# Attention and feed-forward on eight cores: first batch and last three batches written out in new orders on all queues

**Trace summary.** How to read it: one execution, slowest core, us unless ns; L and a number is a source line. 1 busy time by engine, 2 the same in 40 slices (tenths; PEclk the granted TensorE clock), 3 DMA queues, 4 the chain that set the end, 5 groups by cost and what they waited for, 6 DMA issues and landing times.

```text
span 384.2 us, 6364 instructions; the slowest of 8 cores (378.8 to 384.2 us)
## 1 busy us (share of the span) xinstructions
PE 338.7 (88%) x2172; PEld 265.6 (69%) x2172; DVE 278.4 (72%) x492; ACT 255.5 (67%) x591; POOL 156.8 (41%) x151
## 2 busy tenths in 40 slices
PE   0467589899999999999588699999999999999994
PEld 0255477687877777787466477777788887888873
DVE  3767758799797978698757968797667666565663
ACT  1804178888889798788568767565565685666662
POOL 8164434022040404021102225667665586656542
PEclk9996869999999999999889999999999999999999
DMA  7909286684919295696900000000000011000002
GB/s 198 295 27 131 49 122 99 99 123 68 149 40 128 54 126 69 91 159 145 112 0 3 2 0 2 1 0 2 0 1 2 0 55 56 0 0 3 0 0 109
DMA packets 17455, 24.19 MB, mean 63 GB/s; under 512 B 6416, under 2 KB 7440, under 8 KB 17296
## 3 DMA queue, kind: packets, MB, share of 16 engines
q1 hardware_dynamic: 17008, 23.14, 35.4%
q10 hardware_dynamic: 416, 0.66, 0.7%
HBM read 9.11 MB, written 2.10 MB: 29 GB/s over the span
## 4 chain that ended last, share of the span: by engine, by line
PE 76%; DVE 14%; ACT 3%; issue 3%; POOL 2%; DMA 1%; POOLq 0%; SPq 0%; DVEq 0%; ACTq 0%
PE et_ps L937 7%; PE et_ps L1573 7%; PE misc_a L926 7%; PE misc_b L926 7%; PE scores L1555 6%; PE scores L1556 6%; PE misc_c L926 6%; PE av_ps L1019 5%; PE misc_b L1573 3%; PE scores L997 3%; PE av_ps L1573 3%; PE misc_a L1555 3%; PE misc_a L1556 3%; PE misc_b L937 3%; DVE value L66 2%
## 5 line engine op out<-in xcount | busy, mean ns | idle before, releaser
L389 ACT ACTIVATE e<-scores,shift 128x128 f32<-128x128 f32 x256 | 73.8, 389 | 17.9 <-DVE shift L717 16.5
L1365 POOL TENSOR_TENSOR part<-part 128x512 f32<-128x512 f32 x43 | 56.4, 1313 | 20.1 <-DVE part L1484 20.1
L1484 DVE SCALAR_TENSOR_TENSOR part<-scores,gu_scale_columns,part 128x512 f32<-128x512 f32 x58 | 43.3, 749 | 27.4 <-ACT part L1423 25.8
L1423 ACT ACTIVATE part<-scores,gu_scale_columns 128x512 f32<-128x512 f32 x58 | 39.7, 686 | 26.4 <-PE scores L1556 26.4
L260 POOL TENSOR_TENSOR qr<-qr,sine_products 128x512 f32<-128x512 f32 x8 | 10.3, 1282 | 103.0 <-DVE sine_products L695 103.0
L717 DVE TENSOR_REDUCE shift<-scores 128x4 f32<-128x512 f32 x64 | 43.3, 682 | 11.5 <-PE scores L997 11.5
L1555 PE MATMUL scores<-zT,w_gu 128*128 128x512 f32 x116 | 46.6, 402 | 1.3 <-DVE part L1484 1.0
L398 ACT ACTIVATE et<-et_ps 128x512 f32<-128x512 f32 x64 | 40.0, 626 | 10.0 <-PE et_ps L937 8.5
L1556 PE MATMUL scores<-zT,w_gu 128*128 128x512 f32 x116 | 45.3, 390 | 0.0
L1372 POOL TENSOR_TENSOR h<-part,h 128x512 fp32r<-128x512 f32 x21 | 28.0, 1335 | 33.7 <-ACT h L1443 33.7
L937 PE MATMUL et_ps<-ident,e 128*128 128x128 f32 x256 | 41.4, 287 | 0.0
(11 more groups left out here) (140 smaller groups left out, 702.1 us busy)
## 6 DMA issues: line engine op xcount, KB each, us to landing
kstack<-kT SPq DMA_DIRECT2D x48, 128.0 KB, 4.6
qstack<-qT SPq DMA_DIRECT2D x24, 256.0 KB, 8.3
x_all<-in_x SPq DMA_DIRECT2D x8, 256.0 KB, 8.6
out<-x_all SPq DMA_DIRECT2D x8, 256.0 KB, 2.1
dn_scale<-in_L_ffn_down_scales SPq DMA_DIRECT2D x1, 1408.0 KB, 6.5
wq_raw<-in_L_xattn_Wq SPq DMA_DIRECT2D x1, 1024.0 KB, 11.0
wo_raw<-in_L_xattn_Wout SPq DMA_DIRECT2D x1, 1024.0 KB, 11.8
ctx<-in_ctx SPq DMA_DIRECT2D x7, 128.0 KB, 8.5
```

The source lines that it names most:

```text
L389: last = act.activation(b.e[u % 2][:, i * P:(i + 1) * P], S[u % 2][:, i * P:(i + 1) * P], ACT.Exp, bias=b.shift[u % 2][:, i:i + 1])
L1365: engine.tensor_tensor(x[:, :], x[:, :], b.part[kind][1][i % RING][:, :], ALU.add).then_inc(sem.up_added if kind else sem.gate_added, 1)
L1423: act.activation(part[:, :], bank[:, :], ACT.Copy, scale=scale).then_inc(sem.act_scaled, 1)
L1484: dve.scalar_tensor_tensor(out=part[:, :], in0=bank[:, :], scalar=scale, in1=part[:, :], op0=ALU.mult, op1=ALU.add).then_inc(sem.dve_scale ...
```

**Timings so far.**

- time, median of 3: 386.22 us
- profiled execution, its own time: 385.99 us
- its span, slowest core (7): 384.2 us
- spans of the other cores: 378.8 to 380.6 us
- TensorE (PE) busy: 338.7 us, 88%
- VectorE (DVE) busy: 278.4 us, 72%
- ScalarE (ACT) busy: 255.5 us, 67%
- GpSimd (POOL) busy: 156.8 us, 41%
- chain that ended last: PE 76%, DVE 14%, ACT 3%, issue 3%, POOL 2%, DMA 1%

**Task.**

```python
def xattn(x, ctx, pos_map, ctx_pos_map, Wq, Wkv, Wout, bout):
    q = (x @ Wq).reshape(b, n, 32, 16)
    k, v = jnp.split(ctx @ Wkv, 2, axis=-1)        # each reshaped to 32 heads of 16
    q = apply_axial_rope(q, pos_map)
    k = apply_axial_rope(k, ctx_pos_map)
    w = jax.nn.softmax(jnp.einsum('bqhd,bkhd->bhqk', q, k) * scale, axis=-1)
    return jnp.einsum('bhqk,bkhd->bqhd', w, v).reshape(b, n, 512) @ Wout + bout

def ffn(x, gate_up_packed, gate_up_scales, down_packed, down_scales):   # inner width 1408
    w_gu = dequant_fp4(gate_up_packed, gate_up_scales, 128)
    w_down = dequant_fp4(down_packed, down_scales, 128)
    gate, up = jnp.split(jnp.einsum('bsh,oh->bso', x, w_gu), 2, axis=-1)
    y = jnp.einsum('bsi,hi->bsh', jax.nn.silu(gate) * up, w_down)
    return y / jnp.sqrt(jnp.mean(y * y, axis=-1, keepdims=True) + 1e-6)

x = x + xattn(layernorm(x), ctx_1024, pos, pos, Wq, Wkv, Wout, bout)   # x: (64, 128, 512)
x = x + ffn(layernorm(x), ...)
```

**Patch.** The queues' instructions up to the end of batch 0's stage, and those from batch 5's stage to the end of feed-forward round 6, are written out in other orders; the loop remains for t = 1 to 4. The same arithmetic is done on the same tiles. In the prologue:

- the loads of context 0 and of the key weights go from ScalarE's queue to SyncE's, whose order is new;
- VectorE takes the statistics of batch 0 ahead of the angles of the sine tables;
- ScalarE makes the tables between the high parts of the key and of the query weights, and loads the exponential's table after the first query;
- GpSimd clears one of the two key stacks ahead of the first layer norm and the other later;
- TensorE cuts the query projections of batches 0 and 1 in halves with other work between them, and takes the exponentials' transposes of unit 0 right after the third scores.

At the other end, the four statistics of the feed-forward's layer norm stand one by one among the work of batch 5, its mean and variance, normalising and transposes later among batches 5, 6 and 7, and the down weights' steps and round 6 are placed singly. Waits for a bank's reader that stood in the loop are now in the transposes, one semaphore counts each statistic, and the first low part of the down weights also waits for the last query stack.

```diff
--- before.py
+++ after.py
@@ -33,7 +33,7 @@
 COPIES = 3
 PIECE = 4
 RING = 3
-WRITTEN = 6
+WRITTEN = 7
...
             load_x(0)
             sp.dma_start(tmp.pos[:, :, :], A_pos).then_inc(sem.pos_loaded, 16)
+            load_ctx(0)
+            sp.dma_start(tmp.wkv[:, :, 0:DIM], A_wkv[:, 0:DIM].rearrange("(k p) n -> p k n", p=P)).then_inc(
+                sem.wk_loaded, 16)
             sp.dma_start(tmp.wq[:, :, :], A_wq.rearrange("(k p) n -> p k n", p=P)).then_inc(sem.wq_loaded, 16)
-            load_x(1)
-            load_ctx(1)
             sp.dma_start(tmp.wkv[:, :, DIM:2 * DIM], A_wkv[:, DIM:2 * DIM].rearrange("(k p) n -> p k n", p=P)).then_inc(
                 sem.wv_loaded, 16)
+            load_piece(0)
+            load_ctx(1)
+            load_x(1)
+            sp.dma_start(tmp.wo[:, :, :], A_wo.rearrange("(k p) n -> p k n", p=P)).then_inc(sem.wo_loaded, 16)
+            spread_k(0)
+            spread_q(0)
+            load_x(4)
             load_x(2)
-            sp.dma_start(tmp.wo[:, :, :], A_wo.rearrange("(k p) n -> p k n", p=P)).then_inc(sem.wo_loaded, 16)
+            load_ctx(3)
+            load_piece(1)
             sp.dma_start(b.gu_scale[:, :, :], A_gus).then_inc(sem.gu_scale_loaded, 16)
-            load_piece(0)
-            load_piece(1)
             sp.dma_start(c.bout[:, :], A_bout.rearrange("(a n) -> a n", a=1).broadcast_to([P, DIM])).then_inc(
                 sem.bout_loaded, 16)
-            spread_k(0)
-            spread_q(0)
+            load_x(3)
             load_ctx(2)
-            load_x(3)
             spread_k(1)
             spread_q(1)
-            for t in range(tiles - 1):
-                if t + 3 < tiles:
-                    load_ctx(t + 3)
+            load_piece(2)
+            spread_q(2)
+            spread_k(2)
+            for t in range(1, 5):
+                load_ctx(t + 3)
                 if t + 4 < tiles:
                     load_x(t + 4)
                 load_piece(t + 2)
-                if t + 3 == tiles:
-
-                    sp.wait_ge(sem.q_done, tiles)
-                    sp.dma_start(tmp.dn_scale[:, :, :], A_dns.rearrange("(a g) o -> a g o", a=1).broadcast_to(
-                        [P, KI, DIM])).then_inc(sem.dn_scale_loaded, 16)
-                if t + 2 < tiles:
-                    spread_k(t + 2)
-                    spread_q(t + 2)
+                spread_k(t + 2)
+                spread_q(t + 2)
+            sp.wait_ge(sem.q_done, tiles)
+            sp.dma_start(tmp.dn_scale[:, :, :], A_dns.rearrange("(a g) o -> a g o", a=1).broadcast_to(
+                [P, KI, DIM])).then_inc(sem.dn_scale_loaded, 16)
+            spread_k(7)
+            load_piece(7)
+            load_piece(8)
+            spread_q(7)
 
...
             set_zeros(b.kstack[0])
-            set_zeros(b.kstack[1])
             rstd(0)
-
-            for i, (ready, src, hi, lo) in enumerate(V_PARTS):
-                pool.wait_ge(sem.w_hi, Q_DONE + i + 1)
-                pool.tensor_tensor(lo[:, 0], src[:, 0], hi[:, 0].bitcast(F32), ALU.subtract).then_inc(sem.wv_lo, 1)
+            set_values()
             rope_add_k(0)
             rstd(1)
             rope_add_q(0)
-
-            for v in b.v:
-                pool.memset(v[:, :, :], 0.0).then_inc(sem.v_zeroed, 1)
-            pool.wait_ge(sem.v_zeroed, 2)
-            for v in b.v:
-                pool.memset(v[:, :, HD:HD + 1], 1.0).then_inc(sem.v_ones, 1)
+            value_weight_low(0)
+            value_weight_low(1)
+            out_weight_low(0)
+            set_zeros(b.kstack[1])
+            out_weight_low(1)
+            out_weight_low(2)
+            rope_add_q(1)
+            out_weight_low(3)
+            rope_add_k(1)
             rstd(2)
+            rope_add_q(2)
             pool.wait_ge(sem.bout_loaded, 16)
             add_bias(0)
+            rope_add_k(2)
             add_bias(1)
-            rope_add_q(1)
-            rope_add_k(1)
-
-            for i, (ready, src, hi, lo) in enumerate(O_PARTS):
-                pool.wait_ge(sem.w_hi, V_DONE + i + 1)
-                pool.tensor_tensor(lo[:, 0], src[:, 0], hi[:, 0].bitcast(F32), ALU.subtract).then_inc(sem.wo_lo, 1)
-
-
-            for t in range(last - 1):
+            add_bias(2)
+            rstd(3)
+            for t in range(1, 5):
                 rope_add_q(t + 2)
-                if t + 3 < tiles:
-                    rstd(t + 3)
+                rstd(t + 3)
                 add_bias(t + 2)
                 rope_add_k(t + 2)
-
-
+            add_bias(7)
             norm.rstd(pool, 0)
+            rope_add_q(7)
+            rope_add_k(7)
             down_low(pool, 0)
...
-            act.dma_start(b.ctx[0][:, :], A_ctx[0]).then_inc(sem.ctx_loaded[0], 16)
-            act.dma_start(tmp.wkv[:, :, 0:DIM], A_wkv[:, 0:DIM].rearrange("(k p) n -> p k n", p=P)).then_inc(
-                sem.wk_loaded, 16)
-
-            act.wait_ge(sem.angles, 2)
-            sines, cosines = (x[:, :, :].unsqueeze(3).broadcast_to([P, tiles, HD // 2, HPT // 2])
-                              for x in (tmp.ang_s, tmp.ang_c))
-            act.activation(c.sin[:, :, 0, :, :], sines, ACT.Sin, scale=-1.0)
-            act.activation(c.sin[:, :, 1, :, :], sines, ACT.Sin)
-            act.activation(c.cos[:, :, 0, :, :], cosines, ACT.Sin)
-            act.activation(c.cos[:, :, 1, :, :], cosines, ACT.Sin).then_inc(sem.tables, 1)
-
-            act.wait_ge(sem.const_set, 3)
-            act.activation(c.unused[:, :], c.ln_eps[:, :], ACT.Exp)
             ctx_hi(0)
-            weight_high(K_PARTS)
+            weight_high(K_PARTS[0])
             x_hi(0)
-            weight_high(Q_PARTS, SOFTMAX_SCALE)
-            weight_high(V_PARTS)
+            weight_high(K_PARTS[1])
+            sine_tables()
+            weight_high(Q_PARTS[0], SOFTMAX_SCALE)
+            weight_high(Q_PARTS[1], SOFTMAX_SCALE)
+            weight_high(Q_PARTS[2], SOFTMAX_SCALE)
+            weight_high(Q_PARTS[3], SOFTMAX_SCALE)
+            weight_high(V_PARTS[0])
             k_hi(0)
+            weight_high(V_PARTS[1])
+            weight_high(O_PARTS[0])
+            weight_high(O_PARTS[1])
             q_hi(0)
+            exponential_table()
+            weight_high(O_PARTS[2])
+            x_hi(1)
             v_copy(0)
+            weight_high(O_PARTS[3])
             ctx_hi(1)
-            x_hi(1)
-            weight_high(O_PARTS)
-            act.wait_ge(sem.gu_scale_loaded, 16)
-            act.activation(c.gu_scale[:, :, :], b.gu_scale[:, :, :], ACT.Copy).then_inc(sem.gu_scale_copied, 1)
             exps(0, 0)
+            q_hi(1)
+            exps(0, 1)
             k_hi(1)
-            q_hi(1)
-
-
-            for t in range(last - 1):
+            gu_copy(0, MC)
+            exps(0, 2)
+            et_copy(0, 0)
+            v_copy(1)
+            x_hi(2)
+            exps(0, 3)
+            et_copy(0, 1)
+            exps(0, 4)
+            gu_copy(1, MA)
+            et_copy(0, 2)
+            exps(0, 5)
+            ctx_hi(2)
+            et_copy(0, 3)
+            gate_up_scales()
+            et_copy(0, 4)
...
-            angles()
             stats(0)
             mean_variance(0)
             normalise(0)
+            angles()
             ctx_lo(0)
-            weight_low(K_PARTS, 0)
             x_lo(0)
-            scaled_query_low()
-            dve.wait_ge(sem.tables, 1)
+            key_weight_low(0)
+            key_weight_low(1)
+            query_weight_low(0)
+            query_weight_low(1)
+            query_weight_low(2)
+            query_weight_low(3)
             rope_k(0)
             stats(1)
             mean_variance(1)
+            unpack(0, (0,))
             rope_q(0)
             k_lo(0)
             normalise(1)
+            unpack(0, (1,))
             q_lo(0)
+            x_lo(1)
+            unpack(0, (2, 3))
             ctx_lo(1)
+            rope_q(1)
+            maxima(0, 0)
+            rope_k(1)
+            maxima(0, 1)
+            q_lo(1)
+            maxima(0, 2)
             stats(2)
             mean_variance(2)
-            x_lo(1)
-            unpack(0, (0, 1, 2))
-            rope_q(1)
-            unpack(0, (3,))
-            rope_k(1)
-            maxima(0, 0)
-            maxima(0, 1)
             k_lo(1)
-            q_lo(1)
             normalise(2)
-            maxima(0, 2)
             stats(3)
             mean_variance(3)
-
-
-            for t in range(last - 1):
+            maxima(0, 3)
+            x_lo(2)
+            maxima(0, 4)
+            unpack(1, (0,))
+            maxima(0, 5)
+            unpack(1, (1,))
+            rope_q(2)
+            ctx_lo(2)
+            maxima(0, 6)
+            maxima(0, 7)
+            rope_k(2)
+            unpack(1, (2, 3))
+            maxima(1, 0)
+            maxima(1, 1)
+            q_lo(2)
+            k_lo(2)
+            maxima(1, 2)
+            normalise(3)
+            stats(4)
+            mean_variance(4)
+
...
-            residual(last - 3)
```

(373 more changed lines are left out.)

303 lines of the change are left out of this document (138 added, 165 removed).

**Predicted.** TensorE was taken to bound the kernel wherever the pipeline is full. 386.2 less 7 (prologue) and 8 (end of attention) gave 371.2 us, shaded to 372.5, range 365 to 381.

**Outcome.** Change in run time: -5.1%.

The changed kernel takes 366.59 us (median of 4; 366.33 to 366.73) against 386.2 before: ratio 0.9491, 95% interval 0.9468 to 0.9514, so 19.6 us or 5.1% less. (The 386.2 leaves out two executions, of 415.7 and 424.2 us, that fell in a slower state which some executions of every kernel show.) The slowest core's span is 364.7 us; the spans lie between 362.5 and 364.7 us, where before one core stood at 384.2 and the others at 378.8 to 380.6.

A forecast was written before the change was run, and what follows sets the result against it.

The forecast's parts named there:

- both terms: The forecast's two gains: 7 us in the prologue and 8 us at the end of attention.
- TensorE bounds the full pipeline: From 60 to 180 us TensorE is busy 117.8 of 120 us; gains come only from the stretches before and after.
- The end of attention gives 8 us: 180 to 240 us: spreading statistics over batch 5 saves 6 of 10.5 us idle, plus 2 us of clock.
- The clock should fall less after a shorter pause: From 180 to 240 us, mean clock 0.91: a shorter pause should lower it less, worth 2 us.
- The prologue gives 7 us: First 60 us: statistics first and half projections bring first exponentials near 39.5 us, not 45.6; 7 of 26.2 us idle.
- The way to the other side: New queue-head waits keep the prologue's 26.2 us idle; about 10 us more in batches 5 to 7: 396 us; chance 0.05.
- The sum: Whole kernel: 386.2 - 7 - 8 = 371.2 us, shaded to 372.5 since a fixed order fails at its slowest member.

**Why the direction and the range were right, and both terms were off.**

The main cause of the gain: at the end of attention, VectorE's queue was badly spread. First it had the feed-forward norm's statistics in a row while TensorE waited for their result, then it was busy only 5.7 and 6.9 of 10 us in two slices of time, and then 9.9 of 10 with the unpacking of the first whole down piece among batch 7's maxima, while TensorE waited again; the granted clock fell as well. Some 2.2 of these 9.9 us were one unpacking instruction that took 2.57 us, not 0.40, beside GpSimd's work. The new orders level VectorE's work and take that step out of GpSimd's way. With the end of the change alone the kernel took 370.0 us against 386.1, which is 16.0 of the 19.6 us. TensorE's busy time from 180 to 240 us rose from 49.5 us at a mean clock of 0.91 to 58.4 at 1.00. Two parts were undone alone in the new kernel: the early statistics (4.5 us lost) and the early unpacking (7.5 us lost). That is 12.0 of the 16.0; the rest, with TensorE's own new order, was not measured by itself.

- **TensorE bounds the full pipeline, and gains can only come from two stretches with holes, the first 60 us and 180 to 240 us.** Right. With the same 2172 matmuls the rest of the run is the same: on one core 16.7 of 17.8 us were gained before the first feed-forward product, and the rounds behind it kept all of that.
- **The end of attention gives 8 us: 6 of TensorE's 10.5 us idle from 180 to 240 us, and 2 of the clock.** The mechanism held for the statistics, the size failed: 16.0 us. The step that failed was to let 4.5 us of the idle time stand and to name only the spreading of the statistics as what would close it. Moving only the statistics early in the old kernel gave 6.1 us, and undoing only that in the new one cost 4.5. The second part, waits of 1.4 and 1.0 us for exponentials, 0.4 for the divided values and 1.4 for the unpacked piece within about 8 us, stood where VectorE unpacked among the maxima; putting only that unpacking back late in the new kernel cost 7.5 us. In the end nearly all the 10.5 us went: 1.6 idle was left from 180 to 240 us. And the clock was worth more than 2 us: 49.5 us of busy time at a mean of 0.91 holds an estimated 49.5 x 0.09 = 4.5 us of slower running, all of it given back (clock 1.00).
- **The clock should fall less after a shorter pause.** Right only in that the dip went when the pauses went: in the old kernel the stretch behind the wait of 3.9 us had 0.74 over 10 us on the slowest core, the changed kernel 1.00 there, and with the first whole down piece unpacked late 0.69. The length of the longest pause did not set the size: with the statistics put back late a pause of 2.6 us went with 0.83 over 10 us, and after the same 3.9 us the 20 us from 180 to 200 had 0.88 and 0.95 on core 0, but 0.92 and 0.74 on core 7. The Trainium skill says in "TensorE: Matmul & The Clock Gate", section "What's actually happening", that the throttled state is the default and activity releases it. The traces agree: the low clocks (0.74, 0.69) stand at or right behind TensorE's pauses of 3.9 and 4.4 us. With the statistics alone moved early, 0.66 stands behind 10 us in which TensorE was busy only 6.9, in pauses of 1.4 us and less.
- **The prologue gives 7 us of TensorE's 26.2 us idle in the first 60.** Too much: the new prologue alone gave 4.5 us, and the first exponentials came at 41.3 us on the slowest core, not 39.5. Batch 0's statistics did move up, by 6.6 us. The 45.6 us that the forecast started from was also one late core's; the others stood at 42.1 to 43.6. The step that failed was to take VectorE's durations as fixed. With GpSimd clearing tiles and making weight parts beside it, normalising took 2.04 us where 0.55 is usual, and one unpacking instruction of 0.63 us alone took 1.57, its whole step of three 4.3 us (26.4 to 30.7) where 1.2 is usual. TensorE's next transpose waited 4.0 us for query 0's low part behind that step. At the end of batch 0's stage two more unpacking steps stood ahead of the maxima of batch 1, and TensorE waited another 2.8 us, with its clock at 0.68 from 60 to 70 us. Putting unpacking behind the query's low part did not help: 369.0 us against 366.6, since a step that takes 0.28 us alone then met GpSimd for 4.80. So the traces tie the prologue's shortfall to the overlap of these two engines, but no run took GpSimd's work away to measure it alone, and how much of the missing 2.5 us it is stays open.
- **The way to the other side: new waits at a queue's head, 10 us of them among batches 5 to 7, and 396 us.** Such waits came in the prologue (4.0 and 2.8 us), but not among batches 5 to 7, and they only cut the gain.
- **The sum.** It was 371.2 us, shaded to 372.5; measured 366.6, inside 365 to 381 by 1.6 us. That it lies inside is partly luck: 7 was 2.5 too much and 8 was 8 too little. In the two profiled executions about 2 us of the gain also came from the cores standing closer together (slowest span 384.2 to 364.7, where the middle of the cores went from about 380.2 to about 363).

**What to carry to other kernels.**

Where in-order queues feed a bound engine, read the idle time of the whole stretch, not its longest waits: list the feeding engine's busy time in slices of 10 us, and where a slack slice stands before a crammed one, move work that is ready early (statistics, unpacking) into the slack. Price the pause with the lower clock that follows it, and expect several small waits on one overfull queue to go together. When an order moves work of VectorE, look at what GpSimd does at the new place: a step's duration read elsewhere need not hold there.

**What the runs showed of the hardware.**

Some steps of VectorE that read and write only SBUF were held while GpSimd worked. In the kernel before, the four small steps of the angles took 3.18 us together while GpSimd cleared the key stacks; in the changed one, with GpSimd's large clearings over, 0.39. The sign step of the unpacking takes 0.28 us, and took 1.36 beside a rotary sum and 4.80 beside a weight part and a clearing, ending with the latter (33.65 and 33.49 us). The first instruction of an unpacking step takes 0.40 us, and took 2.57 beside the low part of a down weight (2.35 us). Not every SBUF step was held: the changed kernel's first layer norm statistics took their usual 0.69 us, from 4.32 us on, inside a clearing from 2.12 to 5.63 us. Steps that read PSUM kept their times: the low part of a query 0.67 to 0.69 us, the maxima 0.68. The Trainium skill states in "SBUF — State Buffer", section "Who interferes with whom", that VectorE in a two-port mode and GpSimd share a pair of ports, that whoever issues first holds it for the whole instruction, and that a VectorE step with at most one SBUF input outside those modes does not contend. The traces agree, with the numbers above. That one step waited through two GpSimd instructions in a row (28.85 to 33.65 us) was more than I had reckoned with.
